# Four products of 128x384 that nobody reads ahead of each of two norms, and a new table of where the second layer's steps stand

## The chip, the cores and the metric

The kernel runs on one core of one Trainium2 chip. A core has five engines that run their own instruction streams and wait for one another through semaphores: TensorE (PE; its weight loads are shown apart as PEld), VectorE (DVE), ScalarE (ACT), GpSimd (POOL) and SyncE (SP, which here only issues DMAs). The metric is the device time of one launch in microseconds; lower is better.

## What is computed

A decoder of two post-norm layers over x of 32 x 128 x 128 and a context of 32 x 77 x 128:

```
x = LN(x + causal_attention(x))             # layer 0, 16 heads, position bias
x = LN(x + cross_attention(x, ctx))         # layer 0
x = LN(x + top2_of_8_experts(x))            # layer 0, every expert computed for every row
x = LN(x + linear_attention(x))             # layer 1, elu + 1 feature maps
x = LN(x + deformable_attention(x, ctx))    # layer 1: 5 samples per head at learned offsets
x = LN(x + spiking_mlp(x))                  # layer 1: 5 threshold steps
```

## The kernel before

The 32 batch rows are worked on in 8 groups of B = 4, so that one tile is 128 x 512 (128 features or tokens by four batch rows). Everything is written out instruction by instruction; each engine has its own stream.

**Two halves at a time.** Layer 0 of a group is "half x" (`first`), layer 1 is "half y" (`second`). `run` goes through the half x of group 0 alone, then seven times through half x of group n together with half y of group n-1, then through the half y of the last group alone. Half x's steps are listed in order by `schedule`: `load`, `xT0`, `prep1`, the 22 steps `("a1", i)` of the causal attention, `kv2`, `xT1`, `prep2`, the 22 steps `("a2", i)` of the cross attention, `xT2`, `gates` with `gate_shares`, 18 steps `("m", i)` of the experts (even: the hidden products of an expert, odd: its output products, and on DVE the weighted sum), `end`. The steps of half y stand where the table `BEHIND` puts them: for each engine, behind which step of half x each of them comes. `order_of` merges the two. Every engine works through its own merged list strictly in order, so a step that waits holds up all that stands behind it on that engine.

**Half y's steps.** `xT3`, `kv4`, `kvsum`, `nd`, `ratio`, `y4`, `norm4`, `norm4b`: linear attention and its norm. `xT4`, `q5`, `off`, `place`, `uT`: queries and sample places of the deformable attention; `uT` is written to DRAM and read back by SP, one spread copy per head, into a ring of four `hit` tiles. Then `head` h: DVE compares head h's rows with the key numbers (`hit`, L1292) and weights what PE gathered for head h-1 (`scratch`, L1201); PE gathers head h-1 as 60 small products of `tab` with `hit`; POOL adds the two neighbours (`scratch`, L934). `score` and `mix` q close a quarter of four heads on DVE, with an exponential on ACT between them. `c5T`, `y5`, `norm5`, `norm5b`, `xT5`, `h6`, `square`, `y6`, `spikes`, `out` are the rest. `("tab", p)` makes the table of sampled keys and values for the half y that comes next.

**Attention steps.** At `("a1", i)` and `("a2", i)` PE computes scores S of chunk i (four heads; L498, from `KM` and `qT`), transposes the probabilities of chunk i-4 (L542) and multiplies chunk i-5 by the values (`pt`, `VM`). POOL makes the masked keys `KM` of chunk i+2 (L881), DVE takes the maximum and subtracts it (L1022, L1023 in a2; L1016, L1019 in a1, where POOL subtracts, L908). Scores alternate between two PSUM banks, so chunk i+2 can't be computed before DVE has read chunk i.

**The two norms of the change.** At the last step of each attention DVE adds the residual and takes the moments (L985, L989), POOL computes the inverse deviation (L871, L873), DVE normalizes in two passes over 128 x 512 (L997, L998), and PE then transposes the result (`xT1` and `xT2`, L503), which ACT copies to `xT`. PE's stream at `xT1` in the kernel before:

```
elif step == "xT1":
    pe.wait_ge(ln_ready.sem, ln_ready.at(g, 1))
    transpose_x(g, 1, xs)
```

Ahead of it PE has `kv2` (keys and values of the context, `cT`) to do, and the residual for the next attention (L853) is POOL's in `prep2`, behind the masked keys 0 and 1 and the values.

## Time and profile before

| what | value |
|---|---|
| median of 3 runs | 1776.39 us (1776.16 to 1777.23) |
| the profiled execution: its own time | 1774.85 us |
| its span, first to last instruction | 1773.2 us |
| PE busy / DVE busy / ACT busy / POOL busy | 87% / 73% / 39% / 37% |
| mean granted TensorE clock | 0.904 of full |
| chain that ended last, by engine | PE 63%, DVE 22%, issue 6%, ACT 5%, POOL 4% |

The granted clock is TensorE's: 1.00 is 2.4 GHz, 0.50 is 1.2 GHz, and a value between is a stretch with some of each. A view of waits names the last thing that an idle engine waited for. The profile's page divides the span into 40 slices; finer questions are put to the trace with windows in microseconds from the start of the span.

### The profile page before, as it was taken

How to read it: one execution, taken by the hardware profiler on the slowest of the kernel's cores; microseconds unless marked ns; L12 is line 12 of the kernel's file. 1: busy time of each engine (PE TensorE's matmuls, PEld its weight loads, DVE VectorE, ACT ScalarE, POOL GpSimd, SP SyncE). 2: the span in 40 equal slices, each digit the busy share in tenths (PEclk: the TensorE clock that was granted, in tenths of full speed). 3: DMA queues.
4: the chain of work that ended last, by engine and by line, in shares of the span. 5: the costliest groups of instructions: out<-in, count | busy, mean ns of one | idle time of the engine just before them, and what ended most of it. 6: DMA issues, size and time to landing. Idle time of an engine off the chain costs nothing.

```text
span 1773.2 us, 38032 instructions
## 1 busy us (share of the span) xinstructions
PE 1541.8 (87%) x15424; PEld 1195.1 (67%) x15424; DVE 1302.6 (73%) x2856; ACT 684.2 (39%) x1381; POOL 652.3 (37%) x914
## 2 busy tenths in 40 slices
PE   6779979899889989899898998899898998989463
PEld 4556768667776668676686766866777766867352
DVE  4542779768786788867798597867888677985495
ACT  3443434435234343434343352353534343442100
POOL 8410743218420455207432083303552065320150
PEclk9889989999789998899898997899978998989656
DMA  6000022000310013100220003100031002200040
GB/s 212 1 1 21 1 77 77 13 16 1 100 54 12 16 29 93 34 12 16 68 67 25 22 1 96 58 12 16 4 111 40 12 16 59 76 20 18 27 126 6
DMA packets 28323, 73.85 MB, mean 42 GB/s; under 512 B 3288, under 2 KB 14584, under 8 KB 27768
## 3 DMA queue, kind: packets, MB, share of 16 engines
q1 hardware_dynamic: 28152, 71.42, 13.5%
q8 instruction: 125, 2.05, 0.5%
q14 instruction: 46, 0.38, 0.1%
HBM read 64.73 MB, written 2.75 MB: 38 GB/s over the span
## 4 chain that ended last, share of the span: by engine, by line
PE 63%; DVE 22%; issue 6%; ACT 5%; POOL 4%; DMA 1%; POOLq 0%; SPq 0%; DVEq 0%; ACTq 0%
PE ps L498 56%; PE ps L542 5%; DVE Pq L1016 3%; DVE mx L1019 2%; PE ps L503 2%; DVE stats L985 2%; DVE hit L1292 1%; DVE scratch L1268 1%; DVE xs L997 1%; POOL rs_x L873 1%; DVE xs L998 1%; DVE xs L1001 1%; DVE rden L1030 1%; POOL Pq L908 1%; POOL KM L881 1%
## 5 line engine op out<-in xcount | busy, mean ns | idle before, releaser
L498 PE MATMUL ps<-pt,VM 96*128 96x128 f32 (+1 forms) x2048 | 270.1, 276 | 2.0 <-issue 2.0
L934 POOL TENSOR_TENSOR scratch<-scratch 128x160 f32<-128x160 f32 x256 | 159.5, 641 | 286.9 <-DVE scratch L1201 285.5
L498 PEld LDWEIGHTS ps<-tab,hit 80*128 80x128 bf16 x7680 | 216.1, 100 | 64.2 <-DVE hit L1292 24.2
L498 PE MATMUL ps<-KM,qT 128*128 128x308 f32 (+1 forms) x512 | 244.2, 569 | 11.3 <-ACT cT L727 6.5
L498 PEld LDWEIGHTS ps<-w_proj,hT 128*128 128x128 f32 x2048 | 236.9, 192 | 23.4 <-issue 23.4
L498 PEld LDWEIGHTS ps<-pt,VM 96*128 96x128 f32 (+1 forms) x2048 | 248.2, 192 | 4.8 <-issue 1.9
L498 PE MATMUL ps<-tab,hit 80*128 80x32 bf16 x7680 | 219.1, 182 | 35.0 <-DVE hit L1292 21.4
L881 POOL TENSOR_TENSOR KM<-kT,early 128x512 f32<-128x512 f32 (+1 forms) x256 | 230.6, 910 | 44.0 <-PE ps L498 37.8
L498 PE MATMUL ps<-xT,w_fc 128*128 128x512 f32 x512 | 239.4, 608 | 6.0 <-ACT hT L789 6.0
L789 ACT ACTIVATE hT<-ps 128x512 f32<-128x512 f32 x256 | 152.1, 597 | 237.2 <-PE ps L498 237.1
L498 PE MATMUL ps<-w_proj,hT 128*128 128x128 f32 x2048 | 237.7, 275 | 0.0
L727 ACT COPY pt<-ps 128x512 f32<-128x512 f32 (+1 forms) x256 | 148.5, 580 | 177.0 <-PE ps L542 176.6
L738 ACT ACTIVATE Pq<-Pq 128x512 f32<-128x512 f32 (+1 forms) x256 | 140.3, 548 | 189.1 <-POOL Pq L908 107.6
L542 PEld LDWEIGHTS ps<-early,Pq 128*77 128x77 f32 (+1 forms) x1024 | 124.0, 146 | 102.3 <-issue 52.3
L542 PE MATMUL ps<-early,Pq 128*77 128x128 f32 (+1 forms) x1024 | 159.1, 279 | 18.5 <-ACT yo L727 17.0
L871 POOL TENSOR_TENSOR vare_y<-mv_y,power 128x4 f32<-128x4 f32 x24 | 4.8, 202 | 430.9 <-DVE mv_y L989 430.9
L498 PEld LDWEIGHTS ps<-xT,w_fc 128*128 128x128 f32 x512 | 82.9, 190 | 116.6 <-ACT hT L789 84.1
L1124 DVE SCALAR_TENSOR_TENSOR xb<-ps,gw,xb 128x128 f32<-128x128 f32 x224 | 63.1, 345 | 114.9 <-PE ps L498 114.7
L908 POOL TENSOR_TENSOR Pq<-Pq,mx 128x512 f32<-128x512 f32 x128 | 134.2, 1049 | 36.1 <-DVE mx L1019 36.1
L1292 DVE TENSOR_SCALAR hit<-hit,keys 80x2560 bf16<-80x2560 bf16 x128 | 132.3, 1034 | 11.2 <-DMA hit<-u_rows 10.5
L1201 DVE TENSOR_TENSOR scratch<-ps,w 128x320 f32<-128x320 f32 x256 | 114.8, 480 | 24.2 <-PE ps L498 23.9
L727 ACT COPY xT<-ps 128x512 f32<-128x512 f32 x48 | 28.1, 586 | 228.9 <-PE ps L503 228.9
(159 smaller groups left out, 2091.8 us busy)
## 6 DMA issues: line engine op xcount, KB each, us to landing
hit<-u_rows SPq DMA_DIRECT2D x128, 400.0 KB, 3.6
tab<-tab SPq DMA_DIRECT2D x8, 480.0 KB, 3.8
xin<-in_x_dram SPq DMA_DIRECT2D x8, 256.0 KB, 3.3
w_fc<-in_L_ffn_fc_w_dram SPq DMA_DIRECT2D x1, 2048.0 KB, 17.8
out_dram<-xs SPq DMA_DIRECT2D x16, 128.0 KB, 1.9
late<-in_late_dram SPq DMA_DIRECT2D x1, 1453.0 KB, 11.1
ctxin<-in_ctx_dram SPq DMA_DIRECT2D x8, 154.0 KB
hT<-in_mask_BxS_if_dram SPq DMA_DIRECT2D x1, 1232.0 KB, 13.1
```

The source lines that it names most:

```text
L498: return pe.matmul(o, lhsT, rhs, start=start, stop=stop)
L542: m = pe.transpose(ap(("PT", s, k))[0:nk, n * P:(n + 1) * P], Pq[:, k % 4, n, 0:nk], ident[:, :])
L727: act.copy(dst, ap(name) if src is None else src).then_inc(em(name), 1)
L738: act.activation(Pq[:, k % 4, :, 0:nk], Pq[:, k % 4, :, 0:nk], ACT.Exp).then_inc(probs.sem, 1)
L789: act.activation(hT[:, e % 2, c, :], ap(name), ACT.Gelu).then_inc(em(name), 1)
L881: pool.tensor_tensor(KM[:, i % 4, :, 0:nk], spread_rows(kT[:, b * nk:(b + 1) * nk], HC), headmask[:, c * HC:(c + 1) * HC].unsqueeze(2).bro ...
L908: pool.tensor_tensor(Pq[:, k % 4, :, :], Pq[:, k % 4, :, :], mx[:, k % 4, :].unsqueeze(2).broadcast_to([P, HC, P]), ALU.subtract)\
L934: pool.tensor_tensor(kvs[:, h % HH, 2 * p:2 * p + 2, :, :].rearrange("q b n e -> q (b n) e"), gwt[:, k % 4, :, :, 0, :].rearrange("q b n e ...
L1016: dve.tensor_tensor(Pq[:, k % 4, :, :], src, bias1[:, c * HC:(c + 1) * HC, :], ALU.add)\
L1124: m = dve.scalar_tensor_tensor(out=ys[:, b, :], in0=ap(name)[:, b * P:(b + 1) * P], scalar=gw[:, b, e:e + 1], in1=(ys if e else xs)[:, b, ...
L1201: dve.tensor_tensor(gwt[:, k % 4, :, :, :, :].rearrange("q t n s e -> q t (n s) e"), src, bc(w, 2 * E), ALU.mult).then_inc(em(name), 1)
L1292: dve.tensor_scalar(rows, rows, keyrow[0:NR, 0:1], None, ALU.is_equal)\
```

## The change

Two things. PE gets a helper `unread`, called at `xT1` and at `xT2` ahead of the wait for the norm: it waits for the bank that the transposes will use and computes four products of the identity with a 128 x 384 tile of weights into it; the transposes then write over them. And `BEHIND` is replaced for all engines; half x's steps keep their order, and of half y's steps some now stand earlier or later among them.

```diff
+            def unread(g, name, n):
+
+                pe.wait_ge(em(name), bank_free(g, name))
+                for _ in range(n):
+                    mm(ap(name)[:, 0:3 * D], ident[:, :], w1_qkv[:, :])
...
                 elif step == "xT1":
+                    unread(g, ("xT", 1), 4)
                     pe.wait_ge(ln_ready.sem, ln_ready.at(g, 1))
                     transpose_x(g, 1, xs)
...
                 elif step == "xT2":
+                    unread(g, ("xT", 2), 4)
                     pe.wait_ge(ln_ready.sem, ln_ready.at(g, 2))
                     transpose_x(g, 2, xs)
```

The table, old and new place of the steps that move past a step of half x on which that engine has something to do (most other entries change their key and leave the engine's stream as it was):

```
engine  step              behind, before      behind, after
pe      nd                a1 4                a1 3
pe      y4                a1 9                a1 10
pe      head 2, 3, 4      prep2, a2 1, a2 1   a2 0, a2 1, a2 2
pe      head 5, 6, 7      a2 2, a2 4, a2 8    a2 3, a2 6, a2 7
pe      head 8, 9         a2 12, a2 13        a2 10, a2 11
pe      tab 1, h6         m 5, m 8            m 7, m 7
act     mix 0, mix 1      a2 7, a2 18         a2 6, a2 17
act     h6                m 8                 m 6
pool    xT3, xT4          a1 1, a1 15         a1 2, a1 14
pool    head 1, 2         a1 21, a2 2         a2 0, a2 0
pool    head 3 to 7       a2 3,4,5,6,12       a2 2,4,4,9,9
pool    head 8 to 11      a2 17,19,19,19      a2 15,17,20,21
dve     ratio 0           a1 5                a1 4
dve     head 2 to 6       xT1, a2 1,1,3,7     a2 1,1,2,5,6
dve     mix 0             a2 11               a2 8
dve     head 8, 9         a2 12, a2 14        a2 10, a2 12
dve     score 1, mix 1    a2 16, a2 17        a2 15, a2 18
dve     mix 2             behind gate_shares  ahead of gate_shares
dve     norm5             m 6                 m 3
dve     tab 0, tab 1      m 3, m 6            m 6, m 8
dve     spikes 0, 3       m 9, m 10           m 8, m 11
```

SP's entries change too, but among SP's own work (`load`, `uT`, `head` 0 to 15, `("tab", 1)`, `out`) the order is the same as before.

## Rows read from the trace of the kernel before

**Rows 1.** Windows by pass: length, busy us (instructions) per engine, clock, DMA share, GB/s.

```profile
188.36:394.26 205.90, 188.29 (x1931) 146.95 (x1930) 162.02 (x356) 85.89 (x174) 80.44 (x113) 0.94 0.13 39
...
602.21:810.48 208.27, 190.28 (x1931) 148.44 (x1930) 163.49 (x357) 85.89 (x174) 80.40 (x113) 0.93 0.13 39
```

**Rows 2.** Windows by stage: group 0 alone at its two norms, then the third pair.

```profile
69.40:82.40 13.00, 11.27 (x24) 5.72 (x25) 8.62 (x14) 3.52 (x7) 6.81 (x12) 0.50 0.00 0
...
117.00:127.10 10.10, 5.93 (x18) 4.45 (x19) 4.27 (x21) 1.70 (x3) 1.22 (x2) 0.50 0.00 0
...
617.00:622.00 5.00, 4.99 (x32) 3.69 (x32) 4.86 (x8) 2.35 (x5) 4.77 (x6) 1.00 0.00 0
...
659.00:673.00 14.00, 11.04 (x143) 7.96 (x144) 8.05 (x21) 2.18 (x4) 6.43 (x12) 0.52 0.65 176
...
677.00:684.00 7.00, 7.00 (x128) 5.66 (x125) 6.55 (x13) 0.93 (x2) 4.85 (x9) 0.53 0.37 123
684.00:724.50 40.50, 39.67 (x637) 36.56 (x633) 36.85 (x72) 19.71 (x50) 12.81 (x25) 1.00 0.21 63
724.50:735.00 10.50, 6.22 (x133) 6.03 (x134) 7.78 (x21) 0.58 (x1) 5.25 (x8) 0.51 0.14 45
735.00:810.00 75.00, 73.26 (x516) 52.10 (x515) 50.35 (x141) 31.00 (x49) 6.12 (x10) 1.00 0.06 17
```

**Rows 3.** Windows at the first norm, then the second, of the first and third pair.

```profile
245.86:270.36 24.50, 19.97 (x396) 16.02 (x395) 18.86 (x39) 4.51 (x9) 16.07 (x26) 0.72 0.55 153
...
659.71:684.21 24.50, 19.69 (x345) 15.34 (x344) 18.42 (x36) 3.78 (x8) 15.49 (x26) 0.58 0.53 152
...
309.86:321.36 11.50, 7.61 (x167) 7.09 (x164) 8.59 (x29) 1.50 (x3) 5.25 (x8) 0.63 0.02 7
...
723.71:735.21 11.50, 6.92 (x136) 6.48 (x137) 8.71 (x24) 0.58 (x1) 5.25 (x8) 0.55 0.19 63
```

**Rows 4.** Timeline at the first norm of the third pair: start us, duration us, instruction.

```profile
658.87 0.46 PE L498 MATMUL ps<-early,oT 128*128 128x128 f32 x2 [2.20 <-issue]
...
659.68 1.90 PE L498 MATMUL ps<-late,cT 128*96 128x128 f32 x8
...
662.39 0.69 DVE L997 TENSOR_TENSOR xs<-xb,mv_x 128x512 f32<-128x512 f32 x1 [1.41 <-POOL rs_x L873]
...
663.86 1.11 PE L503 MATMUL ps<-early,xs 128*128 128x128 f32 x4 [2.27 <-DVE xs L998]
...
666.41 2.05 PE L498 MATMUL ps<-xT,late 128*128 128x512 f32 x2
666.43 0.88 DVE L1292 TENSOR_SCALAR hit<-hit,keys 80x2560 bf16<-80x2560 bf16 x1 [1.83 <-DMA hit<-u_rows]
...
673.10 3.39 DVE L1292 TENSOR_SCALAR hit<-hit,keys 80x2560 bf16<-80x2560 bf16 x1
```

**Rows 5.** Timeline at the second norm of the third pair.

```profile
724.89 1.78 PE L498 MATMUL ps<-tab,hit 80*128 80x32 bf16 x60 [0.51 <-DVE hit L1292]
...
730.56 1.11 PE L503 MATMUL ps<-early,xs 128*128 128x128 f32 x4 [3.89 <-DVE xs L998]
```

**Rows 6.** Timeline at the norms of group 0, which runs alone.

```profile
64.31 1.03 PE L498 MATMUL ps<-late,cT 128*96 128x128 f32 x8
...
67.02 1.19 DVE L997 TENSOR_TENSOR xs<-xb,mv_x 128x512 f32<-128x512 f32 x1 [1.42 <-POOL rs_x L873]
68.24 1.07 DVE L998 TENSOR_TENSOR xs<-xs,rs_x 128x512 f32<-128x512 f32 x1
...
120.49 1.12 PE L503 MATMUL ps<-early,xs 128*128 128x128 f32 x4 [4.54 <-DVE xs L998]
```

**Rows 7.** Timeline: eight matmuls of 256 columns, eight of 512, at full clock.

```profile
606.59 1.97 PE L498 MATMUL ps<-late,xT 128*128 128x256 f32 x8
...
759.90 3.69 PE L498 MATMUL ps<-xT,w_fc 128*128 128x512 f32 x8
```

**Rows 8.** Timeline of the third pair: the last of the five instructions of `mix` 0.

```profile
701.01 1.30 DVE L1224 TENSOR_REDUCE o<-scratch 128x128 f32<-128x640 f32 x1
```

More of the change, by code:

```diff
@@ L162 @@
     "sp": {
-        "load": ["xT3"], ("a1", 14): ["uT"], ("a2", 8): [("head", 0), ("head", 1), ("head", 2), ("head", 3)],
-        ("a2", 21): [("head", 4)], ("m", 0): [("head", 5), ("head", 6), ("head", 7), ("head", 8), ("head", 9),
-           ("head", 10), ("head", 11), ("head", 12), ("head", 13)], ("m", 12): [("head", 14), ("head", 15)],
-        ("m", 16): [("tab", 1)], "end": ["out"],
+        ("a1", 0): ["xT3"], ("a2", 11): ["uT", ("head", 0), ("head", 1)], ("a2", 20): [("head", 2), ("head", 3),
+           ("head", 4)], ("m", 0): [("head", 5), ("head", 6), ("head", 7), ("head", 8), ("head", 9), ("head", 10)],
@@ L175 @@
-        ("m", 5): [("tab", 1), "y5"], ("m", 7): ["xT5"], ("m", 8): ["h6"], ("m", 9): ["y6"],
[4 rows of a table added]
+           ("head", 9)], ("a2", 16): [("head", 10)], ("a2", 20): [("head", 11), ("head", 12)], ("a2", 21): [
+           ("head", 13)], "xT2": [("head", 14)], "gate_shares": [("tab", 0), ("head", 15)], ("m", 1): [("head", 16)],
+        ("m", 4): ["c5T"], ("m", 5): ["y5"], ("m", 7): ["xT5", ("tab", 1), "h6"], ("m", 9): ["y6"],
     },
     "act": {
[3 rows of a table removed]
+        "prep1": ["xT3"], ("a1", 1): ["kv4"], ("a1", 14): ["xT4"], ("a1", 16): ["q5"], ("a1", 21): ["uT"],
@@ L181 @@
+        ("a2", 6): [("mix", 0)], ("a2", 17): [("mix", 1)], ("m", 0): [("mix", 2)], ("m", 2): [("mix", 3)],
+        ("m", 4): ["c5T"], ("m", 6): ["xT5", "h6"],
     },
     "pool": {
-        ("a1", 1): ["xT3"], ("a1", 11): ["norm4b"], ("a1", 15): ["xT4"], ("a1", 21): [("head", 1)], ("a2", 2): [
-           ("head", 2)], ("a2", 3): [("head", 3)], ("a2", 4): [("head", 4)], ("a2", 5): [("head", 5)], ("a2", 6): [
-           ("head", 6)], ("a2", 12): [("head", 7)], ("a2", 17): [("head", 8)], ("a2", 19): [("head", 9),
-           ("head", 10), ("head", 11)], ("a2", 21): [("head", 12), ("head", 13), ("head", 14), ("head", 15),
-           ("head", 16)], ("m", 0): ["norm5b"], ("m", 17): ["out"],
+        ("a1", 2): ["xT3"], ("a1", 11): ["norm4b"], ("a1", 14): ["xT4"], ("a2", 0): [("head", 1), ("head", 2)],
@@ L191 @@
            ("ratio", 1)], ("a1", 11): ["norm4"], ("a1", 12): ["norm4b"], ("a1", 17): ["scale5", ("place", 0),
-           ("place", 1), ("place", 2)], ("a1", 19): [("place", 3)], ("a1", 21): [("head", 0)], "xT1": [("head", 1),
-           ("head", 2)], ("a2", 1): [("head", 3), ("head", 4)], ("a2", 3): [("head", 5)], ("a2", 5): [("score", 0)],
-        ("a2", 7): [("head", 6)], ("a2", 9): [("head", 7)], ("a2", 11): [("mix", 0)], ("a2", 12): [("head", 8)],
-        ("a2", 14): [("head", 9)], ("a2", 16): [("score", 1)], ("a2", 17): [("head", 10), ("mix", 1), ("head", 11)],
@@ L196 @@
-        ("a2", 20): [("head", 12)], "xT2": [("head", 13), ("head", 14)], "gates": [("head", 15), ("score", 2)],
-        "gate_shares": [("head", 16)], ("m", 0): [("mix", 2), ("score", 3), ("mix", 3)], ("m", 3): [("tab", 0)],
-        ("m", 6): ["norm5", ("tab", 1), "norm5b"], ("m", 7): ["square"], ("m", 9): [("spikes", 0), ("spikes", 1)],
-        ("m", 10): [("spikes", 2), ("spikes", 3)], ("m", 11): [("spikes", 4)], ("m", 13): ["out"],
+           ("place", 1)], ("a1", 19): [("place", 2), ("place", 3)], "kv2": [("head", 0)], "prep2": [("head", 1)],
@@ new lines @@
+        ("a2", 1): [("head", 2), ("head", 3)], ("a2", 2): [("head", 4)], ("a2", 5): [("head", 5)], ("a2", 6): [
+           ("score", 0), ("head", 6)], ("a2", 8): [("mix", 0)], ("a2", 9): [("head", 7)], ("a2", 10): [("head", 8)],
+        ("a2", 12): [("head", 9)], ("a2", 15): [("score", 1)], ("a2", 16): [("head", 10)], ("a2", 18): [("mix", 1)],
+        ("a2", 19): [("head", 11)], ("a2", 20): [("head", 12)], ("a2", 21): [("head", 13)], "xT2": [("head", 14)],
+        "gates": [("head", 15), ("score", 2), ("head", 16), ("mix", 2)], "gate_shares": [("score", 3), ("mix", 3)],
@@ L200 @@
+        ("m", 3): ["norm5"], ("m", 6): ["norm5b", ("tab", 0)], ("m", 8): ["square", ("tab", 1), ("spikes", 0)],
+        ("m", 9): [("spikes", 1)], ("m", 10): [("spikes", 2)], ("m", 11): [("spikes", 3), ("spikes", 4)],
+        ("m", 13): ["out"],
     },
```

11 lines of the change are left out of this document (7 added, 4 removed), and 10 rows, old and new, of the table BEHIND.

## The prediction, made before the changed kernel ran

> **What bounds the kernel now.** I read the chain that ended last, then windows by pass, then windows by stage, then the timeline at the two norms. The chain says PE 63%, DVE 22%. By pass [rows 1], a pair of halves takes some 208.3 us, seven times over; only the first pair is shorter, 205.90 us. So a microsecond saved in a pair counts seven times. By stage [rows 2] a pair has three regimes. From 735 on PE is busy 73.26 of 75 us at full clock: PE bounds it. From 684 to 724.5 PE is busy 39.67 of 40.5 us, but DVE has 36.85 us of work in the same stretch: nothing that frees PE alone is worth more than DVE's 3.7 us of slack there. And behind each norm the clock is at about half: 0.52 from 659 to 673, then 0.53 from 677 to 684, and 0.51 from 724.5 to 735. In a1 DVE is busy 4.86 of 5 us (617 to 622, and so from about 608 to 642), and there a reordering of DVE's own steps moves nothing.
>
> What half clock costs can be read from the kernel itself. Half-clock time of a stretch is twice its length times one minus its clock. At the first norm that is 13.7 us in the first pair and 20.6 us in the third [rows 3]: 6.9 us less. At the second norm it had clock 0.63 where the third had 0.55, over 11.5 us [rows 3]: 1.8 us less. Together 8.7 us less, and that pair was 2.37 us shorter [rows 1]. So I price a microsecond of half clock avoided at 0.27 us, far under the 0.5 of a stretch that PE alone bounds, since DVE sets part of the pace.
>
> **The four products.** Eight instructions of 256 columns span 1.97 us, eight of 512 span 3.69 us [rows 7]; a float32 product is two instructions. Between them, four products of 384 columns are eight instructions in (1.97 + 3.69)/2 = 2.8 us. At half clock two instructions of 512 columns take 2.05 us [rows 4], and a quarter of 3.69 us is 0.92 at full, so the eight take some 5.5 us. There are 16 such batches, two per group.
>
> *Group 0, first norm.* PE ends its work at 65.34 and gets the norm at 69.37 [rows 6]; in that wait the clock falls, and it stays at 0.50 until 82.4 [rows 2]. The products fill 65.3 to 68.1 at full clock. They are hidden by the wait, and I expect the fall not to come: 13.0 us of half clock by 0.27 is 3.5 us gained (up to 5.6, half of PE's 11.27 busy us).
> *Group 0, second norm.* The clock is down already at 117.0, while the transposes start at 120.49 [rows 2, 6]. The products, issued near 116, run mostly at half clock to about 120, which the wait just covers, and bring the clock back earlier than 127.1: I take 1.5 us.
>
> *A pair, first norm.* Here the case is different, and this is the weak point of the change. The clock falls before the wait for the norm: ahead of the last y product PE stood idle 2.20 us, and the eight `cT` products from 659.68 take 1.90 us [rows 4], twice the 1.03 us of group 0 [rows 6]. PE is through at 661.6; the norm comes at 663.86. The wait covers 2.3 us; the products take 5.5 us if the clock stays down, to 667.1, and would hold the transposes up by 3.2 us. But with `cT`'s products they are dense float32 work without a hole, and in the trace every stretch of that kind brought the clock up within a few microseconds (677 to 684, 731 to 735). I take it that the clock rises while they run and that they end near 665.3.
> *The norm itself.* POOL's `head` 1 (an addition that waits for a gather) stood ahead of the masked keys 0 and 1; it now stands behind `("a2", 0)`. So POOL makes `KM` and `VM` at 662.4, alongside DVE's two normalizing passes. These took 0.69 us each with POOL idle [rows 4], and 1.19 + 1.07 us in group 0, where POOL did just this [rows 6]: +0.9 us, xs at 664.7. The Trainium skill (SBUF — State Buffer, Who interferes with whom) has the rule: the port pair of VectorE and GpSimd is an exclusive lock, and the one that comes second blocks for the whole instruction. By that rule each pass waits for a whole instruction of POOL, and the sum would be as much larger as those are long; the trace agrees that the two slow each other, with 0.50 and 0.38 us. Both delays run side by side, so transposes start at about 665.3, 1.5 us late.
> *Behind it.* From there the clock is full where it was half up to 684: halving what they took there, transposes 0.45 (of 1.11), q2T 1.0 (of 2.05) [rows 4], five score products 0.5 each, four probability transposes 0.3 together: 4.3 us of PE time. The gathers don't matter: 60 products take 1.78 us at half clock [rows 5] and hardly less at full. Scores now alternate with gathers one by one (S0, head 2, S1, head 3, S2, head 4), so DVE gets its scores earlier, and `hit`, which took 3.39 us at 673.10 instead of 0.88 beside an unbroken run of POOL's work [rows 4], should find gaps. Against it, `mix` 0 (five DVE instructions, the last of 1.30 us [rows 8], from 699.15 to 702.31 with it, 3.2 us) now stands ahead of the reading of chunk 8, and PE's score 10 waits for that. Stepping both streams through by the durations of the rows, PE reaches score 10 at about 694.1 instead of 696.2, and the last y product at about 721.5 instead of 723.9: net 2.4 us early.
> *A pair, second norm.* Before, PE ends the gather at 726.7 and the transposes start at 730.56 [rows 5]; the clock is down since 724.5, after a stretch with mostly gathers. The gathers stand there again, so the products run at half clock at first: 5.5 us against a wait of 3.9 us, less if the clock rises under them. I take transposes held up by 0.7 us, and 1.4 us won behind them (transposes 0.45, gates 0.9): +0.7 us net gain, before what is lost on DVE's side.
> *Cross-check.* Half-clock time: 20.6 us at the first norm, of which I leave 8 (the start, and a relapse in the gathers), and 10.3 us at the second, of which I leave 6. That is 17 us less, 4.6 us at 0.27; minus the transposes held up (1.5 and 0.7, of which DVE's slack hides little): 2.4 us. Step by step it was 2.4 + 0.7 = 3.1. I take 2.6 us per pair.
>
> **The rest of the table, costed at about nothing.** In a1 `nd` and `ratio` 0 move ahead of score 4: DVE does the same instructions in another order, and score 6, which waits for DVE's reading of chunk 4, slips about 0.7 us on PE, covered by DVE being behind. `xT4` ahead of POOL's subtraction 14 delays it 0.9 us; ACT takes that chunk up 0.1 us later. Were that cover gone it would be 0.9 us per pair. In the experts `norm5` now stands ahead of expert 1's sum: y5 follows expert 1's products without `tab` 1 between, residual and moments take 2.0 us, the sum 1.1 us, and expert 2 needs the bank 3.5 us after y5 (four hidden products before it [rows 7]): margin 0.2 us, cost 0 to 0.3. `spikes` 0 ahead of expert 3's sum likewise: 1.5 + 1.1 us against 3.5. `xT5`, `tab` 1, `h6` in a row on PE: the copy of xT5 is covered by `tab` 1's products. SP's order is unchanged. The last half y alone keeps its order but for `mix` 0 and 1, one place: nothing.
>
> **Sum.** 7 x 2.6 + 3.5 + 1.5 = 23.2 us. The profiled execution took 1774.85 us (span 1773.2 and 1.65 around it), 1.54 us under the median of the runs. 1774.85 - 23.2 + 1.54 = 1753.2 us.
>
> **The rivals.** A difference under 0.2% (3.6 us) is about what a measurement of this kernel can't tell from no change.
> - *DVE takes it back.* For it: DVE's 36.85 of 40.5 us, POOL's keys beside the norm, `mix` 0 earlier. Then only 0.5 us per pair stays: 3.5 + 5.0 = 8.5 us, 1768 us (1765 to 1779).
> - *Slower: the products run wholly at half clock in the pairs.* Transposes at 667.1 and 732.2 instead of 663.86 and 730.56, 3.2 + 1.6 us per pair; some of it falls into waits for DVE, 3 us stay; group 0's gain with it: 21 - 5 + 5 (if that fails too) gives 1792 to 1797 us. It decides where the clock comes up after PE could have had the norm, about 665 and 731. For it: the clock is down before they begin, and gathers follow at once. Against: how soon dense work raised it elsewhere.
> - *The products do nothing.* They lie in waits, and the clock does what it did: 1776 us, same.
> - *Larger.* The clock stays up through both norms: 31 us less half clock by 0.27, less 0.9, 7.4 us per pair, and 5: 1719 us. Against it: the idle time that lets it fall in a pair lies ahead of the products.
>
> **Chances.** Forecast (1740 to 1766) 0.50, DVE takes it back 0.20, slower 0.14, nothing 0.08, larger 0.08. Faster is the first, the last and 0.12 of the second: 0.70. Same is 0.06 of the nothing case and 0.05 of the second: 0.11. Slower is the rest: 0.19. The range 1736 to 1782 leaves out the slower case and most of the larger.
>
> **What would show it.** The clock by windows: near 1.00 at group 0's first norm, and over 0.8 in the 24.5 us from the last y product of a1 in a pair (0.58 before). Transposes of xT1 some 6 us after the `cT` products begin, not 4.2 or 7.5. L997 near 1.2 us there. A pair of 205.7 us. The experts' 75 us unchanged. I would be wrong if the clock in the pairs rises only with the attention's own products, if it falls again between scores and gathers, or if PE waits for DVE at score 10 and gives the lead back.

## The result, and the profile after

| kernel | median | runs | ratio to before, 95% interval |
|---|---|---|---|
| before | 1776.81 us | 1776.16 to 1779.11 | |
| after | 1767.02 us | 1766.14 to 1769.18 | 0.9944 [0.9927, 0.9962] |

The change makes the kernel 9.8 us faster, where 23.2 us were forecast (1753 us). The direction was right and the size was off by more than half.

Windows by pass of the kernel after, the first and the third pair (columns as in [rows 1]):

```profile
184.44:390.43 205.99, 193.33 (x1947) 148.49 (x1946) 164.09 (x356) 86.49 (x174) 84.52 (x113) 0.98 0.14 39
596.61:803.51 206.90, 193.30 (x1947) 148.56 (x1946) 163.94 (x356) 86.53 (x174) 84.49 (x113) 0.98 0.14 39
```

Against [rows 1] the third pair is 1.4 us shorter at a clock of 0.98 instead of 0.93, and the first is no shorter. PE has 16 more instructions, two times eight for the products.

Windows by stage of the third pair of after: from the third norm to the first (the causal attention, a1), from the first to the second (a2), from the second to the third (experts), each from the start of DVE's first normalizing pass:

```profile
596.61:657.68 61.07, 53.65 (x327) 40.08 (x326) 51.55 (x98) 31.72 (x69) 41.70 (x48) 1.00 0.03 7
657.68:722.13 64.45, 60.01 (x1024) 51.47 (x1023) 56.66 (x110) 22.70 (x55) 30.13 (x48) 0.94 0.34 99
722.13:803.51 81.38, 79.64 (x598) 57.02 (x597) 55.72 (x149) 32.12 (x50) 12.65 (x19) 0.99 0.06 16
```

And the same three stages of the kernel before:

```profile
602.21:662.39 60.18, 53.04 (x321) 39.67 (x319) 51.45 (x98) 31.53 (x69) 41.68 (x47) 0.98 0.04 11
662.39:728.56 66.17, 59.05 (x1018) 51.84 (x1018) 56.48 (x111) 22.29 (x55) 28.12 (x50) 0.84 0.32 93
728.56:810.48 81.92, 78.18 (x592) 56.92 (x593) 55.56 (x150) 32.07 (x50) 10.60 (x17) 0.96 0.06 16
```

Here the story starts: two stages are shorter, and a1, which the forecast left alone, is 0.9 us longer at full clock. Over all seven pairs the starts of L997 and L1006 give these sums:

| stretch | before | after | difference | forecast |
|---|---|---|---|---|
| group 0, first to second norm | 52.00 | 48.05 | -3.95 | -3.5 |
| group 0, second to third | 69.34 | 69.44 | +0.10 | -1.5 |
| a1, seven pairs | 421.26 | 428.80 | +7.54 | 0 |
| a2, seven pairs | 457.10 | 450.33 | -6.77 | -18.2, with the next |
| experts, seven pairs | 575.02 | 569.38 | -5.64 | |
| behind the last third norm | 131.46 | 132.35 | +0.89 | 0 |

With the start (-0.07) that is -7.9 us, the difference of the two spans (1773.2 and 1765.3).

Timeline of after, PE at the first norm of the third pair; it answers to [rows 4]:

```profile
654.12 0.49 PE L499 MATMUL ps<-early,oT 128*128 128x128 f32 x2 [2.15 <-DVE oT L1040]
...
654.97 1.03 PE L499 MATMUL ps<-late,cT 128*96 128x128 f32 x8
655.84 2.75 PE L499 MATMUL ps<-early 128*128 128x384 f32 x8
660.03 0.66 PE L504 MATMUL ps<-early,xs 128*128 128x128 f32 x4 [1.44 <-DVE xs L1007]
```

The idle time ahead of the last y product is there as before (2.15 us), but in this pair the clock did not fall in it: the `cT` products take 1.03 us, not 1.90, and the eight instructions of the four products 2.75 us. That was 2.8 in the forecast for full clock, and they end 1.44 us before the norm comes.

Not every pair went this way. In the first, second, fourth and sixth the clock fell about the last y product or in the `cT` products, as the forecast had it, and was back at 1.00 some 3 us later. PE in the fourth pair:

```profile
862.65 1.89 PE L499 MATMUL ps<-late,cT 128*96 128x128 f32 x8
864.36 2.76 PE L499 MATMUL ps<-early 128*128 128x384 f32 x8
```

The transposes start 2.35 to 2.42 us behind DVE's first pass in all seven pairs, and a2 takes 63.5 us in these four. In the third and the fifth the clock fell for some 3 us among the scores, 15.6 us behind the first pass (a2 64.5 us), and in the seventh 5.0 us behind it, for 17 us (67.5 us). Windows inside the falls of the third and the seventh:

```profile
673.50:676.50 3.00, 3.00 (x10) 1.96 (x10) 1.41 (x4) 1.01 (x3) 0.55 (x2) 0.50 0.47 143
1489.20:1506.00 16.80, 16.11 (x260) 11.47 (x259) 11.22 (x23) 2.94 (x6) 8.76 (x13) 0.50 0.40 124
```

DVE at the first norm of the third pair, and what follows there:

```profile
657.68 1.19 DVE L1006 TENSOR_TENSOR xs<-xb,mv_x 128x512 f32<-128x512 f32 x1 [1.41 <-POOL rs_x L882]
658.90 1.07 DVE L1007 TENSOR_TENSOR xs<-xs,rs_x 128x512 f32<-128x512 f32 x1
659.90 3.40 DVE L1301 TENSOR_SCALAR hit<-hit,keys 80x2560 bf16<-80x2560 bf16 x2
...
670.11 1.27 DVE L1301 TENSOR_SCALAR hit<-hit,keys 80x2560 bf16<-80x2560 bf16 x1
```

The passes cost 0.9 us more, as forecast: 0.50 and 0.38 us. That is less than a whole instruction of POOL, which the rule quoted in the prediction has them wait for: the two `KM` beside them take 1.81 us together. Behind the first scores the `hit` that took 3.39 us in [rows 4] takes 1.27 us. The slow ones now stand ahead of the first score: two take 3.40 us from 659.90.

The windows of after that answer to [rows 3]: first norm and second norm of the third pair, and first norm of the seventh:

```profile
654.11:678.61 24.50, 21.96 (x359) 16.83 (x360) 19.76 (x41) 5.48 (x11) 15.99 (x24) 0.93 0.56 156
717.63:729.13 11.50, 11.20 (x164) 8.44 (x165) 9.42 (x26) 0.59 (x1) 7.26 (x10) 0.70 0.15 50
1480.48:1504.98 24.50, 22.15 (x341) 16.15 (x342) 17.06 (x35) 3.70 (x8) 15.16 (x22) 0.67 0.54 153
```

Six pairs have 0.93 or 0.94 there (0.58 to 0.72 before), whether the fall lies ahead of the norm or behind it. The seventh has 0.67, and its a2 took 67.50 us where the sixth took 63.46.

Timeline of after, PE at the second norm of the third pair ([rows 5]):

```profile
718.46 1.78 PE L499 MATMUL ps<-tab,hit 80*128 80x32 bf16 x60 [0.30 <-DVE hit L1301]
720.08 4.98 PE L499 MATMUL ps<-early 128*128 128x384 f32 x8
724.89 0.60 PE L504 MATMUL ps<-early,xs 128*128 128x128 f32 x4
```

The products begin at half clock and take 4.98 us; the transposes start 2.76 us behind the norm's first pass, against 2.00 in [rows 5] (730.56 - 728.56): held up 0.76 us, 0.7 in the forecast. They then take 0.60 instead of 1.11. In four pairs of the seven it is so; in the other three they start 2.00 to 2.02 us behind the pass and are not held up.

Timeline of after, PE at the norms of group 0 ([rows 6]):

```profile
65.10 2.75 PE L499 MATMUL ps<-early 128*128 128x384 f32 x8
69.30 0.66 PE L504 MATMUL ps<-early,xs 128*128 128x128 f32 x4 [1.45 <-DVE xs L1007]
...
111.77 2.75 PE L499 MATMUL ps<-early 128*128 128x384 f32 x8
116.47 0.79 PE L504 MATMUL ps<-early,xs 128*128 128x128 f32 x4 [1.96 <-DVE xs L1007]
117.94 2.07 PE L499 MATMUL ps<-w_gate,xT 128*128 128x128 f32 x8 [0.68 <-ACT xT L736]
```

At the first norm the fall does not come. At the second it comes while the transposes run, 1.96 us of idle time behind the products, and the gates take 2.07 us at half clock: nothing won.

### The profile page after: what moved, and what is told of

Its sections match the earlier page's. It is cut to its first block, busy times and chain, and to the rows that moved or that the text cites. A ratio compares the mean times of both kernels' runs of the same rounds, so it can differ in the third digit from the quotient of the medians.

```text
span 1765.3 us, 38302 instructions
## 1 busy us (share of the span) xinstructions
PE 1567.1 (89%) x15552; PEld 1198.4 (68%) x15552; DVE 1312.3 (74%) x2856; ACT 688.6 (39%) x1381; POOL 681.6 (39%) x914
## 3 DMA queue, kind: packets, MB, share of 16 engines
HBM read 64.73 MB, written 2.75 MB: 38 GB/s over the span
## 4 chain that ended last, share of the span: by engine, by line
PE 62%; DVE 23%; issue 6%; ACT 4%; POOL 4%; DMA 1%; DVEq 0%; POOLq 0%; SPq 0%; ACTq 0%
PE ps L499 56%; PE ps L543 5%; DVE hit L1301 2%; DVE Pq L1025 2%; DVE scratch L1210 2%; DVE rden L1039 2%; DVE stats L994 1%; DVE mx L1031 1%; DVE xs L1006 1%; DVE xs L1010 1%; POOL rs_x L882 1%; DVE mx L1028 1%; DVE xs L1007 1%; ACT pv L763 1%; POOL Pq L917 1%
## 5 line engine op out<-in xcount | busy, mean ns | idle before, releaser
L499 PEld LDWEIGHTS ps<-pt,VM 96*128 96x128 f32 (+1 forms) x2048 | 248.2, 192 | 11.3 <-POOL VM L873 7.3
L890 POOL TENSOR_TENSOR KM<-kT,early 128x512 f32<-128x512 f32 (+1 forms) x256 | 245.2, 972 | 13.4 <-PE ps L499 7.3
L499 PE MATMUL ps<-KM,qT 128*128 128x308 f32 (+1 forms) x512 | 231.0, 534 | 19.5 <-ACT cT L736 6.5
L499 PEld LDWEIGHTS ps<-tab,hit 80*128 80x128 bf16 x7680 | 210.0, 97 | 44.1 <-DVE hit L1301 25.5
L943 POOL TENSOR_TENSOR scratch<-scratch 128x160 f32<-128x160 f32 x256 | 164.8, 663 | 189.0 <-DVE scratch L1210 187.0
L499 PE MATMUL ps<-tab,hit 80*128 80x32 bf16 x7680 | 214.5, 179 | 23.8 <-DVE hit L1301 15.9
L880 POOL TENSOR_TENSOR vare_x<-mv_x,power 128x4 f32<-128x4 f32 x24 | 4.9, 202 | 341.7 <-DVE mv_x L998 341.7
```

The source lines that it names most:

```text
L499: return pe.matmul(o, lhsT, rhs, start=start, stop=stop)
L890: pool.tensor_tensor(KM[:, i % 4, :, 0:nk], spread_rows(kT[:, b * nk:(b + 1) * nk], HC), headmask[:, c * HC:(c + 1) * HC].unsqueeze(2).bro ...
L943: pool.tensor_tensor(kvs[:, h % HH, 2 * p:2 * p + 2, :, :].rearrange("q b n e -> q (b n) e"), gwt[:, k % 4, :, :, 0, :].rearrange("q b n e ...
```

## The experiments

Chips differ (the kernel before had medians from 1773.41 to 1779.02 us beside these runs), so kernels of different batches are compared by their ratios. The table gives the mean of the seven pairs for each stage, from the starts of DVE's first normalizing pass in each run's one profiled execution, and the mean clock in the two windows of [rows 3].

| run | ratio, 95% | a1 | a2 (lowest, highest) | experts | clock, norm 1 and 2 |
|---|---|---|---|---|---|
| before | 1 | 60.18 | 65.30 (63.98, 66.17) | 82.15 | 0.61, 0.54 |
| after | 0.9944 [0.9927, 0.9962] | 61.26 | 64.33 (63.45, 67.50) | 81.34 | 0.89, 0.76 |
| products_only | 0.9922 [0.9907, 0.9936] | 60.23 | 65.19 (64.66, 65.63) | 81.21 | 0.82, 0.76 |
| table_only | 1.0100 [1.0084, 1.0117] | 61.11 | 66.45 (65.21, 67.93) | 83.05 | 0.67, 0.53 |
| nd_back | 0.9883 [0.9864, 0.9902] | 60.31 | 64.00 (63.45, 67.22) | 81.33 | 0.90, 0.75 |
| a1_back | 0.9868 [0.9853, 0.9882] | 60.28 | 63.58 (63.44, 64.32) | 81.29 | 0.98, 0.83 |
| norm1_alone | 0.9952 [0.9939, 0.9965] | 60.21 | 63.99 (63.42, 67.25) | 82.95 | 0.92, 0.54 |
| norm2_alone | 1.0023 [1.0014, 1.0033] | 60.25 | 66.79 (65.18, 67.93) | 81.46 | 0.64, 0.76 |
| no_products | 1.0055 [1.0042, 1.0069] | 60.21 | 65.48 (65.24, 66.05) | 82.78 | 0.71, 0.57 |
| six_products | 0.9904 [0.9889, 0.9920] | 60.29 | 63.94 (63.45, 64.45) | 81.35 | 0.96, 0.81 |
| head1_back | 0.9956 [0.9940, 0.9972] | 60.22 | 65.27 (63.59, 66.27) | 81.40 | 0.81, 0.75 |
| gap_two | 1.0008 [1.0000, 1.0017] | 60.21 | 66.03 (65.03, 67.59) | 81.87 | 0.78, 0.95 |
| experts_back | 0.9886 [0.9870, 0.9901] | 60.22 | 63.45 (63.43, 63.50) | 81.17 | 1.00, 0.85 |
| mix0_back | 0.9954 [0.9939, 0.9968] | 60.33 | 65.05 (64.47, 68.49) | 81.36 | 0.91, 0.81 |
| after_again | 0.9939 [0.9923, 0.9956] | 61.19 | 64.60 (63.43, 67.57) | 81.32 | 0.87, 0.79 |
| a1_back_again | 0.9870 [0.9849, 0.9891] | 60.30 | 63.53 (63.11, 64.33) | 81.35 | 0.93, 0.75 |
| nd_early | 0.9944 [0.9927, 0.9961] | 61.88 | 63.96 (63.06, 67.40) | 81.34 | 0.93, 0.79 |
| gap_second | 0.9902 [0.9871, 0.9934] | 60.28 | 63.74 (63.44, 65.50) | 81.61 | 0.92, 0.97 |
| best_again | 0.9866 [0.9848, 0.9885] | 60.24 | 63.45 (63.43, 63.50) | 81.17 | 0.99, 0.85 |
| mix0_earlier | 0.9947 [0.9935, 0.9959] | 60.33 | 65.57 (64.38, 66.05) | 81.22 | 0.94, 0.77 |

**The two halves of the change by themselves.** The products with the old table, and the new table without the products:

```diff
--- products_only: the old BEHIND, and
+                    unread(g, ("xT", 1), 4)
...
+                    unread(g, ("xT", 2), 4)
--- table_only: the new BEHIND, and neither
```

> The four unread products ahead of each of the two norms, with the table of the kernel before. My theory: the products hold the clock up through the first norm (above 0.9 in the 24.5 us from the last y product of a1, 0.58 before) and win 4 us in group 0 and about 1 us per pair: 1765 to 1768 us, a1 unchanged at about 60.2 us from the third norm to the first. Rival, that the new table is what shortens a pair (its scores and gathers alternate one by one, so that PE can use the full clock): then only group 0 gains, 1772 to 1774 us. Second rival, that the clock in the pairs needs the table's order too: the clock stays near 0.58 there.

> The new table without the unread products. My theory: the experts get 0.8 us shorter per pair (5.5 us), a1 gets 1.1 us longer per pair (7.5 us), and the clock behind the norms stays where it was: 1775 to 1779 us. Rival, that the table carries the gain: 1768 to 1772 us, with a2 one microsecond shorter at a clock of 0.58.

Measured: 1765.05 us and 1797.20 us beside 1779.02 us for the kernel before. So 14 us faster and 18 us slower. The two don't add up: the table costs 18 us without the products and about 4 us with them (0.9944 against 0.9922, intervals that overlap). I had the table at no change, which fell; so did my reason for the experts, where I had given the 0.8 us to the table. The products alone bring that stage to 81.21 us, the table alone to 83.05.

The mean of a2 is a surprise: with the products alone it hardly moves (65.19 against 65.30), though the clock went from 0.61 to 0.82. In the third pair it fell from 66.17 to 64.70, but the first and seventh, which were at 63.98 and 64.00 before, rose to 65.18 and 64.93. Two things hold it back. In four pairs the clock fell ahead of the products, and there the transposes start 2.2 to 2.4 us behind the first pass in place of 1.47: with POOL's `head` 1 at its old place the passes are quick, and the products are not yet through. These pairs have 65.2 to 65.6 us, the other three 64.7 to 64.9. And in all seven the clock falls once more, 13 to 15 us behind the norm, for some 7 us. DVE, old table with products, third pair:

```profile
668.00 3.93 DVE L1300 TENSOR_SCALAR hit<-hit,keys 80x2560 bf16<-80x2560 bf16 x1
```

The long `hit` is still there: it belongs to the old order, where POOL works without a break beside it, and DVE's next score stands behind it. With the new table none behind the first score takes over 1.4 us in the third pair. The Trainium skill (SBUF — State Buffer, Who interferes with whom) counts a VectorE `tensor_scalar` in its two-port modes among the instructions that are locked against GpSimd's; the trace agrees that `hit` (0.88 us with POOL idle in [rows 4]) is the instruction that suffers, though not each time: one that ran wholly beside POOL's work, 4.4 us behind the norm, took 0.87 us.

**The a1 entries.** Back to the old places, first `nd` and `ratio` 0 alone, then all of a1:

```diff
-        ("a1", 0): ["xT3"], ("a1", 1): ["kv4"], ("a1", 2): ["kvsum"], ("a1", 3): ["nd"], ("a1", 10): ["y4"],
+        ("a1", 0): ["xT3"], ("a1", 1): ["kv4"], ("a1", 2): ["kvsum"], ("a1", 4): ["nd"], ("a1", 10): ["y4"],
...
-        ("a1", 4): [("ratio", 0)]
+        ("a1", 5): [("ratio", 0)]
--- a1_back also: y4 behind a1 9, POOL's xT3 behind a1 1, xT4 behind a1 15
```

> The changed kernel with nd and ratio 0 back behind a1 4 and a1 5, nothing else. My theory: these two steps alone cost a1 its 1.1 us per pair (nd waits 1.2 us for the masked sums and holds up score 4 behind it): 1759 to 1761 us, a1 at 60.2 us. Rival, that the other a1 entries (POOL's xT3 and xT4 one place away, y4) or the way half y's work is spread cost it: 1765 to 1768 us.

> The changed kernel with nd, ratio 0, y4 and POOL's xT3 and xT4 as in the table of before: the whole of a1 as it was, the rest new. My theory: the same as with nd and ratio 0 alone, 1759 to 1761 us. Rival: where the other entries are the cost, this one gains and the one with only nd and ratio 0 does not. Where neither gains, the microsecond in a1 comes from what ran ahead of it, not from a1's own order.

Measured: 1757.80 and 1755.21 us beside 1779.02. By the ratios the two entries are worth some 11 us, about as much as the whole change had brought. This is what they do. PE, a1 of the third pair, after:

```profile
608.48 2.02 PE L499 MATMUL ps<-qT,scratch 128*128 128x128 f32 x16 [1.21 <-issue]
610.34 1.02 PE L499 MATMUL ps<-KM,qT 128*128 128x512 f32 x2
611.20 0.60 PE L543 MATMUL ps<-early,Pq 128*128 128x128 f32 x4
```

The same with `nd` and `ratio` 0 back (stage start 598.18, not 596.61):

```profile
607.82 2.06 PE L499 MATMUL ps<-KM,qT 128*128 128x512 f32 x4
609.71 0.60 PE L543 MATMUL ps<-early,Pq 128*128 128x128 f32 x4
610.14 1.95 PE L499 MATMUL ps<-qT,scratch 128*128 128x128 f32 x16
```

In after `nd` (16 matmuls) waits 1.21 us, and score 4 and the first transposes of probabilities stand behind it. These start 14.6 us into the stage instead of 11.5. The view gives no releaser for that wait. By the program `nd` waits for the sums that DVE masks, two instructions, and it starts when the first of them is done. DVE then runs dry 21 us into the stage, where before and nd_back have no idle time over 0.3 us from 7 to 42 us. DVE of after:

```profile
607.70 1.28 DVE L1266 TENSOR_TENSOR scratch<-ps,late 128x512 f32<-128x512 f32 x2
...
617.68 0.69 DVE L1025 TENSOR_TENSOR Pq<-ps,bias 128x512 f32<-128x512 f32 x1 [0.78 <-PE ps L543]
```

To tell PE's wait from DVE's order, `nd` stayed early and `ratio` 0 alone went back; two kernels ran again beside it on one chip:

```diff
--- nd_early, against after
-        ("a1", 4): [("ratio", 0)]
+        ("a1", 5): [("ratio", 0)]
--- after_again, a1_back_again: no edit
```

> The changed kernel with only ratio 0 back behind a1 5 on DVE; nd stays ahead of score 4 on PE. Theory: the cost of a1 is PE's: nd waits 1.2 us for the masked sums and score 4 and the transposes of the probabilities stand behind it, so a1 stays at 61 us or more and the time at 1764 to 1768 us. Rival: it is ratio 0's 2.5 us on DVE ahead of the reading of chunk 4; then a1 goes back to 60.2 us and the time to 1757 to 1760 us.

> The changed kernel once more, beside the next two on the same chip. If the 12 us between it and the run with a1 as before are the a1 entries, its ratio is again 0.994 to 0.995, with a1 at 61.1 to 61.7 us and one or more pairs in which the clock behind the first norm falls. Rival: a good part of the 12 us was a difference between chips; then the two kernels lie 8 us apart or less here.

> The kernel with a1 as before and the rest of the table new, once more. Theory: ratio 0.986 to 0.988, 12 us under the changed kernel on the same chip, of which 7.5 are a1's own length and the rest pairs whose clock stays up. Rival: 7 to 8 us, only a1's own length.

Measured: 1767.29, 1766.14 and 1754.88 us beside 1776.94. Between the last two lie 11.3 us on one chip, so it was no difference between chips. With `nd` early and `ratio` 0 late a1 is longer still, 61.88 us: DVE then runs dry for 1.61 us instead of 0.78, about what the third pair's a1 lost (1.6 and 0.9 us). The cost is PE's wait, and once PE waits, DVE had better take `ratio` 0 at once. By stages, after_again lost 6.3 us in a1 and 7.5 us in a2 (some of it is won back behind the last pair), and that a2 is two pairs of 67.57 and 67.42 us, at a clock of 0.67 and 0.68, among five of 63.4. Such a pair (66 us or more at a clock under 0.7) came once in after, once in nd_back, once in nd_early and twice here. It came once each in norm1_alone and mix0_back below too, which have the a1 entries back, and not in six_products and gap_second (gap_two and the kernels without products at the first norm are a case of their own). In the four profiles with all a1 entries back and nothing else against them (a1_back, experts_back and their repeats), 28 pairs, there was none.

**Which norm.** From here on the base is a1_back:

```diff
--- norm1_alone
-                    unread(g, ("xT", 2), 4)
--- norm2_alone
-                    unread(g, ("xT", 1), 4)
--- no_products: both
--- six_products
-                    unread(g, ("xT", 1), 4)
+                    unread(g, ("xT", 1), 6)
```

> Base: the run with a1 as before and the rest of the table new (1755.2 us). Here the products stand only ahead of the first norm. My theory: the first norm's products carry most of it (the half clock there was 20 us, at the second 10), and the stage from the second norm to the third goes back from 81.26 to about 82.2 us: 1755 + 7 to 8 = 1762 to 1763 us, with the stage from the first to the second at 63.5. Rival: the second norm's products matter for the first norm of the next pair as well; then the clock behind the first norm falls below 0.9 and the time is above 1768 us.

> Same base, products only ahead of the second norm. My theory: from the first norm to the second it is 66 to 68 us as with the table alone (63.5 in the base), the rest as the base: 1755 + 7 x 3 + 4 = 1778 to 1784 us. Rival, that the products of the second norm suffice: under 1765 us.

> Same base, no products at all: the a2 and experts part of the new table alone. My theory: the table without the products is worse than the old one, since its scores and gathers alternate from the first norm on and run at half clock there: 1784 to 1790 us (the table alone with its a1 part gave 1797, and the a1 part costs 7 to 12). Rival, that the cost of the table alone was all in a1: 1775 to 1778 us.

> Same base with six products in place of four ahead of the first norm. At full clock four take 2.75 us and leave 1.44 us idle ahead of the transposes; six take 4.1 us and just fill it. Theory: the four already hold the clock at 1.00, so 1754 to 1757 us. Rival, that the idle 1.44 us still costs something: 1750 to 1753 us. If the six are too many, the transposes start later by up to what the clock's level makes of them: 1758 us or more, in pairs whose clock is down.

Measured: 1766.94, 1780.37, 1784.84 and 1758.39 us beside 1775.41. Against no products, the second norm's are worth 4 us, the first norm's 18 us, and both together some 33 us (0.9868 of 1775.41 would be 1752.0), more than the two added up. The experts' stage follows the second norm's alone: with the new table 82.8 to 83.1 us without them, 81.46 in norm2_alone. By the ratios norm1_alone lost 15 us to the base, where 7 to 8 had been expected: that stage went to 82.95 us and not to 82.2, and one pair's a2 took 67.25 us.

In norm1_alone the forecast's own course, seen in four pairs of after, shows with the clock beside it. PE, first norm of its third pair:

```profile
658.02 1.39 PE L499 MATMUL ps<-late,cT 128*96 128x128 f32 x8
659.21 4.12 PE L499 MATMUL ps<-early 128*128 128x384 f32 x8
663.16 0.60 PE L504 MATMUL ps<-early,xs 128*128 128x128 f32 x4
```

Its windows of 1 us show the clock:

```profile
657.60:658.60 1.00, 1.00 (x9) 0.83 (x8) 0.87 (x4) 0.38 (x1) 0.00 (x0) 0.97 0.02 5
658.60:659.60 1.00, 1.00 (x6) 0.94 (x5) 0.67 (x7) 0.18 (x2) 0.20 (x1) 0.50 0.00 0
...
661.60:662.60 1.00, 1.00 (x4) 0.57 (x3) 0.97 (x2) 0.00 (x0) 1.00 (x2) 0.82 1.04 276
662.60:663.60 1.00, 1.00 (x7) 0.55 (x5) 1.00 (x2) 0.00 (x0) 1.00 (x2) 1.00 1.00 251
```

It fell in the `cT` products and rose under the unread ones; they took 4.12 us and the transposes were ready 2.43 us behind the first pass, 0.1 us later than in the base (2.35). The stage took 63.42 us, and pairs that never left 1.00 took the same. So a fall that the products catch costs nothing. That holds for four products. Six are worse (0.9904 against 0.9868): in the three pairs where the clock fell ahead of them they were not through in time (4.92 us in the third pair), the transposes started 3.3 to 3.7 us behind the first pass, and a2 took 64.0 to 64.4 us.

**The other suspects of the forecast.**

```diff
--- head1_back (POOL)
-        ("a2", 0): [("head", 1), ("head", 2)]
+        ("a1", 21): [("head", 1)], ("a2", 0): [("head", 2)]
--- mix0_back: DVE's mix 0 behind a2 11 (from a2 8), ACT's behind a2 7 (from a2 6)
--- mix0_earlier, on experts_back: DVE's mix 0 behind a2 7
--- experts_back: the steps from m 0 on, on PE, ACT and DVE, where the old table has them,
    but for mix 2 and 3 and PE's head 16; POOL's part stays new
```

> Base: the run with a1 as before and the rest of the table new (1755.2 us). Here POOL's head 1 stands ahead of the masked keys again, so that it holds the keys back until the gather is there. Theory: the two normalizing passes take 0.69 us each in place of 1.19 and 1.07, the transposes start 0.9 us earlier behind them, and the four products still fit (they end 1.4 us before the transposes in the base, 0.5 us then): up to 0.9 us per pair, 1749 to 1754 us. Rival: the keys come later and score 0 waits for them, 1755 to 1759 us.

> Same base, with mix 0 back behind a2 11 on DVE and behind a2 7 on ACT. Theory of the prediction: mix 0 (3.2 us on DVE) ahead of the reading of chunk 8 makes PE's score 10 wait and gives part of the lead back; with it back the stage from the first norm to the second shrinks from 63.46 by 0.5 to 1 us: 1748 to 1752 us. Rival, that DVE has the same work to do in the stage either way and ends it at the same time: 1755 us.

> Same base, with the experts' part of the old table (norm5 behind expert 3's sum, tab 1 ahead of y5, h6 one step later, spikes). Theory: the shorter stage from the second norm to the third comes from the products (products with the old table had 80.9 and 81.5 us there, this base 81.26), so the old part costs nothing or gains: 1753 to 1756 us. Rival, that the new part is a gain which the old table's run hid: 1757 to 1761 us.

Measured: 1766.18, 1765.91 and 1753.51 us beside 1773.41 (0.9956, 0.9954, 0.9886). With head 1 back the passes do take 0.69 us each again:

```profile
658.16 0.69 DVE L1006 TENSOR_TENSOR xs<-xb,mv_x 128x512 f32<-128x512 f32 x1 [1.41 <-POOL rs_x L882]
658.89 0.69 DVE L1007 TENSOR_TENSOR xs<-xs,rs_x 128x512 f32<-128x512 f32 x1
```

and yet the kernel is some 16 us slower (0.9956 against 0.9868). The norm comes sooner, but PE often does not: in this pair and three more the clock fell under the `cT` products (here the unread ones took 3.80 us), and the transposes start 2.43 us behind the first pass (2.35 in the base). In the other three they start after 1.47 us. Then, in six pairs of seven, the clock fell 11 to 12 us behind the norm, among the scores, and the window shows 0.72 to 0.86. The one pair without a fall took 63.60 us, no less than the base's 63.44 although its transposes were 0.9 us earlier. So the 0.9 us on the passes is no loss, and what this order costs lies in the pairs whose clock fell.

With mix 0 back, PE waits for DVE further on, at a score product of a2 in the third pair:

```profile
700.92 0.76 PE L499 MATMUL ps<-KM,qT 128*128 128x308 f32 x2 [1.30 <-DVE Pq L1032]
```

a2 takes 64.48 us in six pairs where the base has 63.45, whether or not the clock fell ahead of the norm. I had expected the opposite. Is earlier simply better? The last two kernels have experts_back as their base:

> The kernel with a1 and the experts' part as before, the a2 part new and the products at both norms (1753.5 us), once more. Theory: ratio 0.986 to 0.989, pairs of 204.8 us wherever the clock stays up. Rival: a difference of one or two pairs whose clock falls, 3 to 4 us each, 0.989 to 0.991.

> The same with mix 0 one step of the attention further ahead on DVE (behind a2 7). Putting it three steps back cost 1.0 us per pair. Theory: the gain came from mix 0 being out of the way of the scores that follow at one step of the old place, so one step more changes little: 1752 to 1756 us, 63.4 us from the first norm to the second. Rival, that earlier is simply better: 62.9 us and 1749 to 1751 us; or DVE waits for ACT's exponential ahead of mix 0, above 1757 us.

Measured: 1753.18 and 1768.67 us beside 1776.93. Earlier by one step costs 14 us by the ratios. PE now waits at score 9, in the third pair:

```profile
690.50 0.76 PE L499 MATMUL ps<-KM,qT 128*128 128x308 f32 x2 [1.84 <-DVE Pq L1032]
```

In a1_back it waits at score 10 alone, and for less:

```profile
685.81 0.76 PE L499 MATMUL ps<-KM,qT 128*128 128x308 f32 x2 [0.41 <-DVE Pq L1032]
```

In mix0_earlier DVE has no idle time ahead of mix 0, so it did not wait for ACT's exponential. Two pairs took 64.4 us, and in the other five the clock fell for some 3 us 30 us behind the norm and they took 66.0. DVE's 3.2 us of mix 0 fit at one place, and there alone of the three tried. The old experts' part costs nothing and makes the stage 0.1 us shorter. experts_back has 0.9886 and 0.9866 on two chips and a1_back 0.9868 and 0.9870, which is no measurable difference, and both beat the kernel before and the changed one.

**Filling the other gap too.** Two more products ahead of the last y product:

```diff
+                if i == LAST:                 # gap_two, on a1_back: both attentions
+                    unread(g, ("xT", s), 2)
--- gap_second, on experts_back: only where s == 2
```

> Same base, with two more unread products at the last step of each attention, in the 2.2 us in which PE waits for the last output ahead of y. Theory of the clock: where it fell in a pair it fell in that idle time or right behind it, so the fill steadies it; every pair at 63.4 us from the first norm to the second, and the second norm's clock at 0.85 or above in every pair: 1752 to 1755 us, with less spread from run to run. Rival, that the stages behind are paced by DVE and gain nothing: 1755 to 1757 us. Where the products delay y (they take 1.4 us in 2.2 us of idle time at full clock, 2.8 us at half): above 1757 us.

> The kernel with a1 and the experts' part as before (1753.5 us), with two more unread products ahead of the last output product of the second attention alone. With such fills ahead of both norms the clock of the second norm was 1.00 in four pairs of seven, but it fell behind the first norm. Theory: with the first norm untouched its clock stays at 1.00, and the second norm's goes from 0.85 to 1.00; the stage paced by DVE gains little: 1751 to 1754 us. Rival: a fall avoided at the second norm comes at the next first norm instead, as it did there: 1765 us or more.

Measured: 1775.75 us beside 1773.41, and 1757.60 us beside 1776.94. Filling the very gap that I had blamed undid the whole gain. PE of gap_two at the first norm of the third pair:

```profile
655.32 1.46 PE L499 MATMUL ps<-early 128*128 128x384 f32 x4
657.63 0.49 PE L499 MATMUL ps<-early,oT 128*128 128x128 f32 x2 [0.85 <-DVE oT L1042]
...
659.35 2.75 PE L499 MATMUL ps<-early 128*128 128x384 f32 x8
663.53 0.66 PE L504 MATMUL ps<-early,xs 128*128 128x128 f32 x4 [1.44 <-DVE xs L1009]
...
665.96 2.05 PE L499 MATMUL ps<-xT,late 128*128 128x512 f32 x2
```

Up to the transposes everything is as in after. Then, in all seven pairs and 4 to 5 us behind the first pass, the clock falls where nothing catches it, and a2 takes 65.0 to 67.6 us:

```profile
665.00:666.00 1.00, 1.00 (x44) 1.00 (x40) 1.00 (x1) 0.00 (x0) 1.00 (x2) 0.65 1.07 266
666.00:667.00 1.00, 1.00 (x7) 0.44 (x3) 1.00 (x2) 0.00 (x0) 1.00 (x2) 0.50 0.69 165
```

At the second norm alone the fill raises that norm's clock from 0.85 to 1.00 and leaves the stages at 63.45 and 81.17 us: no gain. In the first two pairs the clock fell behind that norm (0.88 in the window) and the experts took 82.7 and 82.6 us, as in three pairs of gap_two, and one run of the six took 1774.5 us.

## Why the prediction was wrong

**The products' cost and cover: right.** 2.8 us at full clock (measured 2.75), hidden in group 0, the second norm's transposes held up 0.76 us (0.7) in four pairs of seven, the passes beside POOL +0.9 us, the experts' stage shorter by 0.8 us per pair with the hold-up in it (0.7 in the forecast). At the first norm the transposes were to start 1.5 us later behind the pass; they started 0.9 us later (2.35 to 2.42 us, 1.47 before).

**Group 0: 5.0 us forecast, 3.9 measured.** The first norm gave 3.95 for 3.5. The second gave nothing for 1.5: the clock fell there behind the products instead of ahead of them.

**The clock at a pair's first norm: right in four pairs of seven.** The forecast had the fall ahead of the products and the rise beneath them. That happened in the first, second, fourth and sixth pair of after, at no cost (63.5 us). In the other three it did not fall there but later: for some 3 us among the scores in two, which cost 1.0 us each, and for 17 us in one, which cost 4.0. Why it stayed up through the same 2.15 us of idle time in these pairs is not settled; gap_two shows that this idle time is not the only place where it falls.

**The step that failed: the a1 entries "costed at about nothing".** The forecast said that what slips on PE is "covered by DVE being behind". It had counted the order of the steps and DVE's load from 617 to 622, and not the wait inside `nd`: 1.21 us for the masked sums, with score 4 and the transposes queued behind it. DVE's backlog, which was to cover that, is gone by 617, and DVE waits 0.78 us. That is 7.5 us over seven pairs, shown by taking two entries back (a1 60.31 and the time by 0.6%), and as PE's wait by nd_early. The forecast had even put a price on its own loss of cover, 0.9 us per pair, but on POOL's subtraction.

**The rest of the miss: a2.** 18.2 us were forecast for a2 and the experts together, 12.4 came. Without the a1 entries a2 falls from 457.10 to 445.05 us and the experts from 575.02 to 569.03: 18.0 us. The difference in a2 is the two pairs at 64.5 us and the one at 67.5, that is, the three whose clock fell behind the norm. The course behind the norm was stepped through well: PE was to reach score 10 at 31.7 us behind the third pair's first pass (694.1) and the last y product at 59.1; it reached them at 31.8 and 59.8 in after and at 30.8 and 58.8 in a1_back, with the foretold wait for DVE at score 10, 0.41 us. The whole sum, -23.2 us of 1776, is then what a1_back measures: ratio 0.9868, or 0.9870 again, 23 us (by the spans of the profiles, 1773.2 and 1753.7, it is 19.5). Part of this agreement is luck. The seven pairs were all credited with the third pair's gain, though the first and the seventh stood at 64.0 us before. And mix 0's earlier place was booked as a loss, where its old place costs 1.0 us per pair.

**The price of the clock: 0.27 us per us, right only with the table and among the scores.** In after, the seventh pair has 16.2 us of half clock in its window and the sixth 3.4 (24.5 us, clocks 0.67 and 0.93); they differ by 4.04 us in a2: 0.32. The third pair's 3 us among the scores cost 1.0 us, about 0.3, and the sixth's 3 us under the products cost nothing. With the old table, the third pair went from 20.6 to 6.9 us and gained 1.47: 0.11, and two pairs got longer. The Trainium skill (TensorE: Matmul & The Clock Gate, HAM oscillation — how this bites in real kernels) puts the loss at half of the time at low clock; by an estimate from that the seventh pair would have lost 6.4 us against the sixth. The trace shows 4.04. That DVE's share of the pace makes up the rest is the forecast's argument and was not shown by itself.

**The rivals.** "DVE takes it back" named 1768 us, next to the measured 1767, for a reason that did not hold: a2 was shorter, and DVE's passes and mix 0 were not where the time went. Of the slower rival's course nothing was seen with the new table: in every run with four products and `head` 1 at its new place, the transposes of the first norm start within 0.1 us of 2.35 us behind the pass. At second norms the course was near it: the longest batch of any run took 5.4 us and its transposes started 1.2 us late. With the old table the products did hold them up, by 0.7 to 1.0 us in four pairs of products_only.

**Open.** Why the clock falls ahead of the norm in one pair, behind it in another and not at all in a third of the same kernel (one, one and five pairs of a1_back); whether the a1 entries or only the moments at which they bring PE to the norm make the difference in a2. The entries of a2 were not taken apart beyond `head` 1 and `mix` 0, and the list of moves above lacks three of DVE's: `score` 0 from a2 5 to a2 6, `head` 10 from a2 17 to a2 16, `head` 16 ahead of `gate_shares`.

## What to carry to other kernels

A step moved ahead on an in-order queue brings its waits along: cost it by what it waits for at the new place and by what is queued behind it, not by its own work. Price a clock gain only together with the order that can use it, by running the two halves of a change apart and together (here -0.8%, +1.0% and -0.6%, and -1.3% with the a1 entries put back). When one pair is better than the rest before the change, don't multiply the gain of the typical pair by all of them. And look at every pair of the changed kernel: the third pair alone said that the clock did not fall ahead of the norm, and in four of seven it did.

## What the runs showed that I had not expected

- Filling idle time of PE does not only raise the clock: with four instructions more in the gap ahead of each norm it fell a few us behind the first norm in all seven pairs, where the base had one late fall in seven; a2 lost 1.6 to 4.2 us per pair and the kernel 1.4% (1.0008 against 0.9868).
- A half-clock stretch of some 3 us that ends under the unread products costs nothing, 63.42 us against 63.44 at a clock of 1.00 throughout; the same 3 us among the scores cost 1.0 us.
- One DVE step of 3.2 us moved ahead by one attention step cost 14 us (0.9947 against 0.9866), and moved back by three 15 us (0.9954 against 0.9868); both show as a wait of PE for a score bank, 1.84 and 1.30 us against 0.41, and with the step ahead the clock fell once more in five pairs of seven.
